# Layer stack with the residual stream held by features, shifted in place, and the last layer's tiles finished one at a time

## The diff under test

The four tiles of the stream are kept by features in `stream[t]`, 128 features by 129 columns, with the upper 64 features one column to the right, so that columns 0 to 127 are the shifted tile and the sum is taken in place. `turn_y` is left only for the first layer, and `turn_attended`, `xs` and `xf` go. The output projection and the last product of the feed-forward part swap stationary and moving operand, so that their result comes out by features. VectorE then adds it in two instructions, one for each half of the features. ScalarE copies one column from the tile before, once for each of the two sums (`carry_tokens`, `carry_attended`), and scales the edge column in place. The spread of the inverse deviation becomes a transpose. In the last layer two matmul pairs with the identity (`turn_final`) bring the attended tile back by tokens, ScalarE copies it to `y`, and VectorE scales it and adds the input early (`add_input`). The last product there stays by tokens, is scaled and added, and the tile is stored at once; `add_and_store` with its block goes. The fill stage has one more step for the zeroed tiles. Layer 0 writes the turned tile straight into `stream`.

```diff
@@ -229,6 +228,17 @@
     def att_of(layer, t):
         return att[units.index((layer, t))]
 
+    def follows(n):
+
+        return n in range(N) and units[n][1] > first_tile(units[n][0])
+
+    LAST = DEPTH - 1
+    last_units = [n for n, (layer, _) in enumerate(units) if layer == LAST]
+    first_units = [n for n, (layer, _) in enumerate(units) if layer == 0]
+    tokens_placed = first_units + [n for n in range(len(first_units), N) if follows(n) or units[n][1] == EDGE_TILE]
+    carried = [n for n in attending if follows(n) and n - 1 in att]
+    edged = [n for n in attending if units[n][1] == EDGE_TILE]
+
     def in_order(cycle, every_unit):
...
@@ -238,11 +248,12 @@
     PROJECTIONS = (("k", 2, 1), ("q", 0, 1), ("v", 0, 1), ("k", 3, 1), ("v", 1, 1), ("q", 1, 1))
     TURNS = (("k", 3, 0), ("q", 1, 0), ("probs", 0, 0), ("probs", 1, 0), ("q", 0, 1), ("out", 0, 0), ("out", 1, 0),
              ("k", 2, 1))
-    SMALL_A = (("y", 0, 1), ("attended", 0, -1), ("variance", 0, -1), ("gates", 0, -1), ("down", 0, -1))
+    SMALL_A = (("y", 0, 1), ("variance", 0, -1), ("final", 0, -1), ("gates", 0, -1), ("down", 0, -1))
     SMALL_B = (("attention", 0, -1), ("mean", 0, -1), ("std", 0, -1), ("values", 0, -1))
     projections = in_order(PROJECTIONS, ("k", "v"))
     turns = in_order(TURNS, ("k",))
-    in_small_a = in_order(SMALL_A, ("y",))
+    in_small_a = [use for use in in_order(SMALL_A, ("y",))
+                  if use[2] in {"y": first_units, "final": last_units}.get(use[0], attending)]
     in_small_b = in_order(SMALL_B, ())
     projection_of = {use: i for i, use in enumerate(projections)}
...
@@ -376,7 +390,11 @@
 
                     load_attention_weights(sp, early, ffn, 1)
                     load_feedforward_weights(sp, early, ffn, 1)
+            for i, n in enumerate(last_units):
+                after(sp, S["summed"], SUMS * (i + 1) - 1)
+                sp.dma_start(out[i], y[:, units[n][1], :]).then_inc(S["stored"], 16)
             sp.wait_ge(v_stored, 16 * (1 + VALUES * N))
+            sp.wait_ge(S["stored"], 16 * len(last_units))
...
             def turn_y(n):
-                if not 0 <= n < N:
-                    return
-                layer, t = units[n]
-
-                if layer:
-                    after(pe, S["ffn_added"], att_of(layer - 1, t))
-                else:
-                    after(pe, y_ready, t)
+                if n not in first_units:
+                    return
+                t = units[n][1]
+                after(pe, y_ready, t)
                 free_small(in_small_a, ("y", 0, n))
                 pe.transpose(yT_ps, y[:, t, :], ident[:, :]).then_inc(S["yT_ready"], 1)
 
             def tokens_ready(n):
                 layer, t = units[n]
                 pe.wait_ge(attn_weights[layer % 2], loaded(layer, ATTN_DMAS))
-                after(pe, S["xs_filled"], n)
-                if t == EDGE_TILE:
-                    after(pe, S["xs_edged"], layer)
+                if layer:
+                    after(pe, S["ffn_added"], att_of(layer - 1, t))
+                if n in tokens_placed:
+                    after(pe, S["tokens_placed"], tokens_placed.index(n))
...
@@ -526,26 +541,31 @@
                 after(pe, end_added, 2 * FRAME_TILES - 1)
                 free_small(in_small_b, ("attention", 0, n))
                 for p in range(PAIRS):
-                    mm = pe.matmul(wo_ps, oT[:, p, :], wo[units[n][0] % 2][:, p, :],
+                    mm = pe.matmul(wo_ps, wo[units[n][0] % 2][:, p, :], oT[:, p, :],
                                    start=(p == 0), stop=(p == PAIRS - 1))
                 mm.then_inc(S["wo_ready"], 1)
 
-            def turn_attended(n):
+            def turn_final(n):
+
+                if n not in last_units:
+                    return
+                after(pe, S["attn_added"], att[n])
+                free_small(in_small_a, ("final", 0, n))
+                attended = stream[units[n][1]]
+                for half, shift in ((slice(0, DIM // 2), 0), (slice(DIM // 2, DIM), 1)):
+                    mm = pe.matmul(final_ps[:, half], attended[:, shift:shift + P], ident[:, half], start=True, stop=True)
+                mm.then_inc(S["final_ready"], 1)
+
+            def mean(n):
                 if n not in att:
                     return
                 after(pe, S["attn_added"], att[n])
-                free_small(in_small_a, ("attended", 0, n))
-                pe.transpose(y4T_ps, y[:, units[n][1], :], ident[:, :]).then_inc(S["y4T_ready"], 1)
-
-            def mean(n):
-                m = att.get(n)
-                if m is None:
-                    return
-                after(pe, S["xf_filled"], m)
-                if units[n][1] == EDGE_TILE:
-                    after(pe, S["xf_edged"], units[n][0])
+                if n in carried:
+                    after(pe, S["carried"], carried.index(n))
+                if n in edged:
+                    after(pe, S["edged"], edged.index(n))
                 free_small(in_small_b, ("mean", 0, n))
-                pe.matmul(mean_ps, mean_w[:, :], xf[m % 2][:, 0:P], start=True, stop=True).then_inc(S["mean_ready"], 1)
+                pe.matmul(mean_ps, mean_w[:, :], stream[units[n][1]][:, 0:P], start=True, stop=True).then_inc(S["mean_ready"], 1)
 
             def variance(n):
                 if n not in att:
...
@@ -559,7 +579,7 @@
                     return
                 after(pe, S["rstd_ready"], att[n])
                 free_small(in_small_b, ("std", 0, n))
-                pe.matmul(rstd_ps, rstd[:, 0:1].to_broadcast([P, P]), ident[:, :], start=True, stop=True)\
+                pe.transpose(rstd_ps, rstd[:, 0:1].to_broadcast([P, P]), ident[:, :])\
                   .then_inc(S["rstd_spread"], 1)
...
@@ -591,8 +611,12 @@
                 free_small(in_small_a, ("down", 0, n))
                 for j in range(PARTS_F):
                     k = FM if j else FM + 1
-                    mm = pe.matmul(down_ps, hid[0:k, P * j:P * j + P], w2[b][0:k, j, :],
-                                   start=(j == 0), stop=(j == PARTS_F - 1))
+                    h, w = hid[0:k, P * j:P * j + P], w2[b][0:k, j, :]
+
+                    if n in last_units:
+                        mm = pe.matmul(down_ps, h, w, start=(j == 0), stop=(j == PARTS_F - 1))
+                    else:
+                        mm = pe.matmul(down_ps, w, h, start=(j == 0), stop=(j == PARTS_F - 1))
                 mm.then_inc(S["down_ready"], 1)
 
             end_tensor(pe)
...
@@ -601,7 +625,6 @@
                 turn_y(n + 1)
                 project_out(n - 1)
                 scores(n, 0)
-                turn_attended(n - 1)
                 turn_k(n, 3)
                 project_qk(n + 1, 2)
                 mean(n - 1)
...
@@ -614,6 +637,7 @@
                 turn_probs(n, 0)
                 project_v(n + 1, 1)
                 spread_std(n - 1)
+                turn_final(n - 1)
                 values(n, 0)
                 turn_probs(n, 1)
                 up_gates(n - 1)
...
-            def edge_of(column, done):
-
-                act.activation(column, column, ACT.Copy, scale=edge[top, 0:1]).then_inc(done, 1)
-
-            def fill_xs(n):
+            edge_column = slice(EDGE_COLUMN, EDGE_COLUMN + 1)
+
+            def carry_tokens(n):
+
+                if not follows(n):
+                    return
+                layer, t = units[n]
+                now, before = stream[t], stream[t - 1]
+                if layer:
+                    after(act, S["dev_ready"], att_of(layer - 1, t))
+                    after(act, S["ffn_added"], att_of(layer - 1, t - 1))
+                else:
+                    after(act, S["tokens_placed"], n - 1)
+                first = act.activation(now[top, 0:1], before[top, P:P + 1], ACT.Copy)
+                if layer and t != EDGE_TILE:
+                    first.then_inc(S["tokens_placed"], 1)
+
+            def place_tokens(n):
 
                 if not 0 <= n < N:
                     return
-                now, before = xs[n % 2], xs[1 - n % 2]
-
-                after(act, S["proj_ready"], last_projection.get(n - 2, -1))
-                after(act, S["xs_filled"], n - 1)
-                act.activation(now[top, 0:1], before[top, P:P + 1], ACT.Copy)
-                after(act, S["yT_ready"], n)
-                act.activation(now[low, 0:P], yT_ps[low, :], ACT.Copy)
-                act.activation(now[top, 1:1 + P], yT_ps[top, :], ACT.Copy).then_inc(S["xs_filled"], 1)
-                if units[n][1] == EDGE_TILE:
-                    after(act, S["xs_filled"], n)
-                    edge_of(now[top, EDGE_COLUMN:EDGE_COLUMN + 1], S["xs_edged"])
+                layer, t = units[n]
+                now = stream[t]
+                if layer == 0:
+                    after(act, S["yT_ready"], n)
+                    if t == EDGE_TILE:
+                        act.activation(now[top, edge_column], yT_ps[top, EDGE_COLUMN - 1:EDGE_COLUMN], ACT.Copy,
```

(160 more changed lines are left out.)

## The program it belongs to

```python
x = L0_attn_hidden_states                                  # (1, 2048, 128)
h = _layernorm(x) * (1 + ca) + sa
x = x + ga * _L0_attn_ref(h, ...)                          # global attention, 16 heads of 8
h = _layernorm(x) * (1 + cb) + sb
x = x + gb * _L0_ffn_ref(h, ...)

def _L0_ffn_ref(x, ...):                                   # DEPTH = 6
    for i in range(DEPTH):
        x = attn_layer(shift_tokens(x), Wqkv[i], q_scale[i], k_scale[i], Wo[i]) + x
        x = ffn_layer(shift_tokens(x), ln_g[i], ln_b[i], W1[i], b1[i], W2[i], b2[i]) + x
    return x

def shift_tokens(t):                                       # upper half of the features: one token later
    a, s = jnp.split(t, 2, -1)
    s = jnp.pad(s, ((0, 0), (1, 0), (0, 0)))[:, :-1]
    return jnp.concatenate([a, s], -1)
```

## Where the time went without the edit

| what | value |
|---|---|
| time, median of 3 runs | 695.01 us (693.73 to 696.81) |
| profiled execution | 692.02 us, span of its slowest core 690.2 us |
| spans of the 8 cores | 682.4 to 690.2 us, mean granted clock 0.942 to 0.966 |
| TensorE matmuls | 616.2 us busy, 89% of the span |
| VectorE | 519.4 us, 75% |
| ScalarE | 447.1 us, 65% |
| GpSimd | 372.9 us, 54% |

### Profiler output for the unedited kernel

One profiled execution on the slowest core, in us unless ns is written; L12 is line 12 of the kernel. 1 busy time (PEld: TensorE's weight loads), 2 busy tenths in 40 slices (PEclk: granted clock), 3 DMA queues, 4 the chain that ended last, 5 costly groups with the idle time before them and its releaser, 6 DMA issues. The chain is left out here.

```text
span 690.2 us, 15918 instructions; the slowest of 8 cores (682.4 to 690.2 us)
## 1 busy us (share of the span) xinstructions
PE 616.2 (89%) x5727; PEld 354.0 (51%) x5727; DVE 519.4 (75%) x1000; ACT 447.1 (65%) x894; POOL 372.9 (54%) x399
## 2 busy tenths in 40 slices
PE   3827999999999988589998899999999999999984
PEld 2402333333332323257665567776776677777674
DVE  4537887777773765689876788889888888888862
ACT  4601676766754665357776567778787877788771
POOL 5600001222020031688785889878877987987730
PEclk9955999999995999899999999999999999999996
DMA  6643223224442230265232553373453445542310
GB/s 132 148 119 106 79 86 100 94 89 134 164 140 75 76 100 21 58 190 144 73 78 93 143 122 94 94 218 92 99 183 93 107 144 154 121 97 71 83 34 11
DMA packets 56613, 73.55 MB, mean 107 GB/s; under 512 B 11604, under 2 KB 37208, under 8 KB 55756
## 3 DMA queue, kind: packets, MB, share of 16 engines
q1 hardware_dynamic: 55184, 71.67, 37.8%
q10 hardware_dynamic: 840, 0.84, 0.4%
q0 software_dynamic: 512, 0.02, 0.0%
HBM read 54.80 MB, written 17.56 MB: 105 GB/s over the span
## 5 line engine op out<-in xcount | busy, mean ns | idle before, releaser
L1806 ACT ACTIVATE probs<-exp_ps 128x448 f32<-128x448 f32 x256 | 127.9, 544 | 99.2 <-PE exp_ps L1742 57.7
L1818 DVE TENSOR_REDUCE maxima<-max_ps 128x1 f32<-128x1024 f32 x112 | 134.2, 1214 | 62.4 <-PE max_ps L1710 36.0
L999 POOL TENSOR_TENSOR rn<-ss,minus_half 128x8 f32<-128x8 f32 x78 | 132.5, 1699 | 6.5
L1006 POOL TENSOR_TENSOR t<-t 128x512 f32<-128x512 f32 x78 | 100.2, 1285 | 42.2 <-DVE t L815 41.7
L1905 POOL DMA_DIRECT2D qst<-mrow x16 | 8.6, 539 | 185.2 <-DVE mrow L1839 185.2
L441 PE MATMUL proj_ps<-wqkv,xs 128*128 128x512 f32 x156 | 82.8, 614 | 2.8 <-DVE t L815 1.9
L1740 PE MATMUL exp_ps<-qst,kst 85*128 85x448 bf16 x256 | 80.7, 371 | 4.2 <-DMA qst<-mrow 3.2
L1755 PE MATMUL acc_ps<-probs,vst 128*9 128x448 f32 x512 | 63.1, 566 | 3.8 <-ACT probs L1806 3.5
L812 DVE TENSOR_TENSOR t<-proj_ps,rot 128x512 f32<-128x512 f32 x78 | 53.7, 688 | 17.0 <-ACT sq L660 16.6
L1702 PE MATMUL max_ps<-kmx,qmx 32*128 32x512 bf16 (+1 forms) x256 | 47.6, 421 | 16.7 <-DMA band<-lines 12.5
L696 ACT ACTIVATE kT<-turn_ps 64x512 f32<-64x512 f32 x80 | 47.4, 592 | 11.5 <-PE turn_ps L458 10.0
(11 more groups left out here) (209 smaller groups left out, 1168.2 us busy)
## 6 DMA issues: line engine op xcount, KB each, us to landing
vw<-v_rows SPq DMA_DIRECT2D x38, 512.0 KB, 6.4
v_rows<-vals SPq DMA_DIRECT2D x40, 256.0 KB, 2.1
wqkv<-in_L_ffn_Wqkv SPq DMA_DIRECT2D x6, 1536.0 KB, 9.4
band<-lines SPq DMA_DIRECT2D x16, 288.0 KB
kst<-k_rows SPq DMA_DIRECT2D x16, 288.0 KB
ctx_rows<-y SPq DMA_DIRECT2D x14, 224.0 KB
wo_l<-in_L_ffn_Wo SPq DMA_DIRECT2D x6, 512.0 KB, 10.5
k_rows<-parts_k SPq DMA_DIRECT2D x8, 256.0 KB
```

Source lines behind the costliest of these rows:

```text
L999: pool.tensor_tensor(rn[:, c, :], ss[:, c, :], minus_half[:, 0:HC], ALU.pow)\
L1006: pool.tensor_tensor(t1[:, c, :], t1[:, c, :], t2[:, c, :], ALU.add).then_inc(C["rot_summed"][c], 1)
L1806: act.activation(probs[step % PROBS][:, :], exp_ps[:, step % RING, 0:FRAME], ACT.Exp)\
L1818: dve.tensor_reduce(maxima[:, h % 2, qt, half:half + 1], max_ps[j % 2][:, :, :], AX.XY, ALU.max)\
```

## Forecast, written ahead of the run

The prediction took TensorE to set the pace in the layer stack. It summed 6 (passes) + 5 (waits) - 1 (VectorE adds) + 2.7 (end) = 12.7 us and predicted 682.5 us, range 675 to 691.

## Measured

Change in run time: -1.1%.

The changed kernel took 688.12 us (684.81 to 689.04, 4 runs) against 695.91 us for the kernel before: a ratio of 0.9888, with a 95% interval of 0.986 to 0.9915, so 7.8 us faster. One of the four runs of the kernel before took 705.12 us, 1.6% above its fastest; without it the median is 695.01 and the gain 6.9 us, so read the gain as 7 to 8 us. The forecast was 682.5 us, with a range of 675 to 691.

A forecast was written before the change was run, and what follows sets the result against it.

The forecast's parts named there:

- TensorE sets the pace, and passes and waits can both be gained: Layer stack: TensorE busy 59.13 of 60 us, partly latency, so fewer passes and closed waits both shorten it.
- 6 us from fewer passes: TensorE: two stream turns gone for nearly every unit, 6.2 and 5.6 us, about half counted, single-pass deviation spread included.
- 5 us recovered from the waits for ScalarE's copy of q: TensorE before the mask product: 8.3 us waiting for ScalarE's k and q copies in 38 cases, 5 us recovered.
- VectorE's doubled adds, charged with 1 us: Sums into the stream: two half adds for one, twice per unit, some 11 us, mostly in idle time; 1 us lost.
- become the chain: Rival: VectorE, at 87%, becomes limiting through 11 us of extra adds; 701 us. Slower by over 0.5%: chance 0.05.
- 2.7 us at the end: Kernel end: 1.7 us from the separate block's end, plus about 1 us of turn and copies in the drained last unit.
- The store part: Separate block at the end: 2.0 us from last add to last instruction, one 0.29 us add stays, 1.7 us gained.
- 0.6 and not 1: Drained last unit: about 1 us of turn and copies was forecast to go.

## Afterwards

### Why the prediction was right in its direction and too large

The kernel got 7.8 us faster (695.91 to 688.12, ratio 0.9888) where 12.5 were forecast. In what follows a step is one round of the loop `for n in steps`, with one tile of 128 tokens, and the undisturbed step is that of a layer's first tile, which took 19.24 us before and 18.42 after. The main cause of the gain is that TensorE's fixed queue lost the two turns of the residual, above all the one at the head of each step, which waited for the feed-forward sum and held up an output projection that did not need it. With a turn at that place and its ScalarE copies put back as idle work the kernel took 696.22 us, ratio 1.0037 to the kernel before, and the undisturbed step went from 18.42 to 19.22 us. This run overstates the price, since its turn waits for two adds where the old one waited for one: of its 0.82 us ahead of the projection 0.43 were there in the kernel before. With the other turn and its ScalarE copies alone put back it took 691.43 us, ratio 0.996. From the first step of the stack to the end these two losses are 8.3 and 5.8 us, more together than the 7.5 us gained there; the longer wait accounts for a part of the excess, and the rest is what the changed kernel pays for things that it brings, named below.

Point by point:

- **TensorE sets the pace, and passes and waits can both be gained.** Right for the undisturbed step. In the two other steps of a layer GpSimd sets a part of the pace, 0.44 and 0.73 us, as cutting its table work shows. From one turn of k on TensorE to the same turn of the next step the undisturbed step fell by 0.68 us (19.24 to 18.56): 0.43 at the turn ahead of the projection, 0.16 at the attended turn (1.17 to 1.02 us from the scores to the k turn), 0.07 at the second scores, and little elsewhere. The single-pass spread of the deviation gained 0.11 us and lost it at once, since the turn behind the next product waits for ScalarE's exponentials. The other 0.14 of the 0.82 us belong to the marker, a VectorE copy that starts 0.47 us ahead of the turn of k in the kernel before; in the changed one it does so by 0.32 us at the start of this step and by 0.47 at its end.
- **6 us from fewer passes, half of what the lone durations sum to.** Not measured by itself. The one place was worth more than its pass, 0.43 us where the turn's own mean is 0.30, as it also held a wait. The single-pass spread, counted in those 6 us, gave nothing that can be measured: with two passes again the steps kept their lengths to 0.01 us and the kernel took 687.64 us (ratio 0.9894).
- **5 us recovered from the waits for ScalarE's copy of q.** This is the step that failed. TensorE's wait before the mask product fell from 8.3 to 7.0 us only, 1.3 us. Half of the 8.3 us stood in four single places outside the steady layers (1.22, 1.08, 0.96 and 0.92 us), and of these the second rose to 1.41 and the last to 1.30. In the three steps of a steady layer (each of the last four, of three tiles) it stood 0.16, 0.49 and 0.10 us, some 3 us in four layers, so 5 us could not come from there; about 0.10 a step are left. The row of 8.3 us also holds 1.2 us that end on no release by ScalarE. ScalarE lost its 29.8 us wait for the attended turn, but its wait for the k turns rose from 11.5 to 44.8 us, since k itself came no sooner in the step behind the tables.
- **Missing from the sum: GpSimd.** Its 3.17 us of table products per layer stand ahead of the norms of k. Before the change its k was ready 0.06 us before TensorE turned it; with the two turns gone TensorE waits 0.65 us for it. The step behind the tables became 0.36 us longer, from 19.14 to 19.50, since the step ahead of it ended sooner and GpSimd did not. With the table work cut to almost nothing the changed kernel took 682.88 us, ratio 0.9823, and the kernel before 694.14 us, ratio 0.9996. So 4.5 us of the forecast 12.5 went to GpSimd, which was 85% busy in the stretch that I read (50.84 of 60 us), and which I did not look at.
- **VectorE's doubled adds, charged with 1 us.** Right as far as the steps show. They cost 0.28 to 0.30 us each as stated, and with one add in place of two the kernel took 686.68 us (ratio 0.9875) with all steady steps unmoved; one step of the first layer was 0.3 us shorter. VectorE at 92% did not become the chain.
- **2.7 us at the end.** Right in size. Between the last of the carried copies and the end of the span 2.0 us were gained by the medians of the cores (33.6 to 31.6 us), but the granted clock falls to its lower level there at other moments on other cores, and at like clock it is 2.5 us (34.08 to 31.60). The store part gave its 1.7: 1.99 us from the last sum to the last instruction became 0.33 between the two starts that replace it. In the drained last unit the path from the attention sum to the deviations shrank from 1.85 to 1.23 us, 0.6 and not 1, and TensorE then waited 0.37 us for the copy of the turned-back tile before the gate products.
- **Other costs that I left out.** In the step of a layer's second tile ScalarE scales the edge column in place and waits 1.1 us for VectorE's sum to do so (6.8 us in all), ahead of the copy of k. With the table work cut, that step still takes 18.92 us where the undisturbed one takes 18.42; before the change, with the same cut, the difference was 0.32. The second tile's step of the last layer, which has no table work, should be compared with these 18.92 us, and takes 20.32 (19.56 before the change): 1.40 us for turning the tile back and adding the input. By TensorE's starts 0.66 of them are there at the second turn of the probabilities, behind the turn back and ScalarE's wait of 0.71 us for it, and 0.74 come later, where TensorE waits for VectorE's products. Neither cost was tried alone.

### What to carry to other kernels

An engine with a fixed queue pays for an operation not only its pass but the wait in front of it, and everything behind it pays too; so the dearest operation to take out is one that stands at the head of a step, waits for a late sum and is followed by work that does not need it. Before counting such a gain, find for each operation that follows the one taken out when its input is ready: an engine that is "just in time" (here GpSimd, by 0.06 us) can be the next limit, whatever its share of busy time. Ask of a wait that is to be recovered in which steps it stands: half of the one forecast here stood outside the steady steps. Measure steps by a marker that runs once per step, as their lengths agree to a few hundredths of a microsecond where whole runs of the changed kernel lie 0.6% apart, and take the marker on the engine whose time you explain: on TensorE the undisturbed step gained 0.68 us, on VectorE 0.82.

### What the runs showed of the hardware

A VectorE add of two SBUF tiles took four times as long beside a GpSimd product. Timeline of the changed kernel, the add in the last layer with the scaling ahead of it, and GpSimd's work beside them:

```profile
647.06 0.28 DVE L1013 TENSOR_TENSOR y<-y,rows 128x128 f32<-128x128 f32 x1
647.38 1.17 DVE L1015 TENSOR_TENSOR y<-y,xa 128x128 f32<-128x128 f32 x1
...
645.73 1.66 POOL L1082 TENSOR_TENSOR rn<-ss,minus_half 128x8 f32<-128x8 f32 x1
647.36 1.03 POOL L1098 TENSOR_TENSOR kn<-t,rn 128x512 f32<-128x512 f32 x1
```

The same line took 0.291 us in its two other executions, and this one took 1.16 or 1.17 us on each of the eight cores. It began 0.02 us after the GpSimd product and ended 0.16 us after it (648.55 and 648.39), 0.88 us late. The Trainium skill, "SBUF — State Buffer", section "SBUF: two separate sides", says that a VectorE operation with two SBUF inputs and a GpSimd operation that reads SBUF take a shared port pair as an exclusive lock, the first one for its whole instruction. This trace agrees with its 1.17 us, but not for every GpSimd operation: the scaling at 647.06 has two SBUF inputs as well and took its usual 0.28 us, though GpSimd's power of 128 by 8 elements had begun before it and ended behind it. The sums into the stream have one input in PSUM, and their means stay at 0.27 to 0.30 us. The slow add is a part at most of the 1.40 us by which its step is too long, since TensorE was 0.66 us late before the add began; how much it makes of the 0.74 us that came later was not tried.

A VectorE add on 64 partitions took as long as one on 128 (0.28 to 0.30 against 0.29 us), so splitting a tile by partitions doubled its time. And a TensorE turn of float32 data is one pass where a matmul of the same shape is two (19 against 38 records of the spread), but the pass saved was worth nothing, as the turn behind the next product waited for another engine.
